# Graph attention on one core: every partition holds 64 neighbouring rows

## The chip, the cores and the metric

The kernel runs on one core of one Trainium2 chip. The metric is device time in microseconds (us). The kernel before took 872.26 us (median of three runs, 870.12 to 872.88).

## The reference

The inputs are x (8192 x 128, float32), adj (8192 x 8192, int32, about four ones in a row) and a vector attn of 256 numbers.

```python
h = maximum(layernorm(x), 0)                 # rows of 128
s_i, s_j = h @ attn[:128], h @ attn[128:]
e = leaky_relu(s_i + s_j.T, 0.2) + where(adj > 0, 0, -1e9)
out = x + softmax(e, axis=1) @ h
```

adj is 268 MB, x and the output are 4.2 MB each. A row without a neighbour has the same -1e9 everywhere, so its weights follow from the scores of all 8192 rows.

## The kernel before, in words

The 8192 rows are cut into 64 tiles of 128 rows, one row for each partition; two tiles make a pair. `x_all` and `h_all` hold all of x and of h in the on-chip memory, as [128 partitions, 64 tiles, columns]. A row of h has 132 columns: 128 values, a one, s_j, s_i and the row's number plus one. Tile t holds rows 128 t to 128 t + 127 (`"(t p) d -> p t d"`), so neighbouring rows lie on neighbouring partitions.

*Head.* SP's queue loads x in four quarters of 16 tiles (L338), with attn after the first. VectorE takes the statistics (L584 to L603), ScalarE the relu (L527), VectorE both scores (L614, L619). GpSimd fills its constants (L375 to L419), then writes h to a table in DRAM, `h_table`, in eight parts, as the scores come (L425); line 0 of the table is the mean of h, and line r + 1 is row r.

*Stream.* SP loads adj in half tiles, 128 pieces of 16 KB each, into a ring of four places (L347); before a place is loaded again SP waits until ScalarE has signed it. ScalarE turns a half tile into signs of bfloat16 and counts the ones (L518). TensorE packs the eight chunks of 1024 columns into one number for each word (L1130), VectorE finds the largest words (L628) and from them the numbers of up to eight neighbours of a row; of a pair's 16 places four are shared, so 12 are gathered. GpSimd gathers 12 x 128 rows of the table by these numbers for each pair (L440), VectorE scores and mixes them two or more pairs later (L725 to L769), and SP stores the pair's output (L352), in order behind the loads of the ring.

*Lists.* Rows that have more neighbours than their places are put on a list of at most 128 for every 16 tiles (a segment) and are done with 16 gathers after their segment (L455, L851). Rows without neighbours and with extreme scores ("lonely") are picked at most four for a partition: `lone_at` holds the tile's number plus one, its eight largest are taken (L868), the row number is worked out from tile and partition (`lone_row`, L877), and after the stream all 8192 scores are weighed for them (L923 to L940).

*Extra pass.* At the end a loop over tiles and blocks of 256 columns serves rows that fit no list (L1056 on). Its counts come from the data; it runs one step at least. In a step SP loads a block of adj (L370), VectorE copies the block's s_j from `h_all` (L1064), TensorE spreads them over the partitions, VectorE and ScalarE make the weights, TensorE multiplies them with rows of `h_all` (L1226), and GpSimd stores the rows (L501).

All order is by hand: each engine's program is written out, with semaphores between them.

Of the kernel before, what the change touches and what calls it, by code (L numbers as in the profile page):

```python
# [5 lines left out]
def graph_attention_kernel(nc: bass.Bass, x: bass.AP, adj: bass.AP, attn: bass.AP, out: bass.AP):  # L6
    fp32, bf16, i32 = mybir.dt.float32, mybir.dt.bfloat16, mybir.dt.int32
    ALU = mybir.AluOpType
# [4 lines left out]
    P = 128  # L13
# [50 lines left out]
    x_t = x.rearrange("(t p) d -> p t d", p=P)  # L64
    out_t = out.rearrange("(t p) d -> p t d", p=P)
    adj_t = adj.rearrange("(t p) c -> t p c", p=P)

    ctx = ExitStack()
    with ctx:
# [128 lines left out]
        lone_key, lone_row, lone_si = end(LONE, fp32), end(LONE, fp32), end(LONE, fp32)  # L198
# [6 lines left out]
        lone_x, lone_out = end(D, fp32), end(D, fp32)  # L205
        assert taken[0] <= HALF
# [92 lines left out]
        far_masked_out = sem("far_masked_out")  # L299
        far_own_ready = sem("far_own_ready")  # L300
# [25 lines left out]
        LONE_HOT = 9  # L326
# [9 lines left out]
        def _(sp):  # L336
# [29 lines left out]
            with sp.Fori(0, tiles) as t:  # L366
                with sp.Fori(0, parts) as c:
                    sp.wait_ge(far_masked_out, DC * t + c + 1)
                    sp.sem_inc(sp_passed, 1)
                    sp.dma_start(far_adj, adj_t[ds(t, 1), :, ds(c * DW, DW)].rearrange("o p w -> (o p) w")) \  # L370
                        .then_inc(far_adj_in, 16)

        @block.gpsimd
        def _(pool):
# [33 lines left out]
            nc.gpsimd.iota(row_far[:, :], pattern=[[P, TILES]], base=int(FAR), channel_multiplier=1,  # L408
                           allow_small_or_imprecise_dtypes=True)
            nc.gpsimd.iota(h_all[:, :, ROW], pattern=[[P, TILES]], base=1, channel_multiplier=1,  # L410
# [10 lines left out]
            per = TILES // CHUNKS  # L421
# [8 lines left out]
            pool.wait_ge(table_out, 16 * (CHUNKS + 2))  # L430
# [145 lines left out]
        def _(dve):  # L576
# [282 lines left out]
            def lone_mark():  # L859
# [6 lines left out]
                nc.vector.tensor_tensor(lone_at, lonely, tile_no[:, :], ALU.mult).then_inc(lone, 1)  # L866
# [5 lines left out]
            def lone_compact():  # L872
# [4 lines left out]
                nc.vector.tensor_scalar(lone_row, top, float(P), h_all[:, 0, ROW:ROW + 1], ALU.mult, ALU.add) \  # L877
                    .then_inc(lone, 1)
                nc.vector.tensor_tensor(equal, tile_no[:, :].unsqueeze(1).broadcast_to([P, LONE, TILES]),
                                        top.unsqueeze(2).broadcast_to([P, LONE, TILES]), ALU.is_equal) \  # L880
                    .then_inc(lone, 1)
                dve.wait_ge(lone, n + 2)
                nc.vector.tensor_tensor(picks, equal, h_all[:, :, SI].unsqueeze(1).broadcast_to([P, LONE, TILES]),
                                        ALU.mult).then_inc(lone, 1)
                dve.wait_ge(lone, n + 3)
# [5 lines left out]
                dve.wait_ge(lone, n + 5)  # L891
                for k in range(LONE):
# [3 lines left out]
                dve.wait_ge(lone, n + 6)  # L896
                nc.vector.scalar_tensor_tensor(lone_many, lone_total[:, LONE:LONE + 1], float(N), lone_few,
                                               ALU.mult, ALU.add).then_inc(lone, 1)
                dve.wait_ge(lone, n + 7)
                nc.vector.tensor_scalar(lone_spill, lone_many, float(P), None, ALU.is_gt).then_inc(lone, 1)  # L900
                dve.wait_ge(lone, n + 8)
                nc.vector.tensor_scalar(lost, lonely, lone_spill[:, 0:1], None, ALU.mult).then_inc(lone, 1)

            def lone_bounds():
# [7 lines left out]
                nc.vector.scalar_tensor_tensor(lone_id, lone_rec, -float(P) - 1.0, lone_absent, ALU.add, ALU.add) \  # L912
# [142 lines left out]
            dve.sem_inc(far_masked_out, 1)  # L1055
            with dve.Fori(0, tiles) as t:  # L1056
                with dve.Fori(0, parts) as c:
# [6 lines left out]
                    nc.vector.tensor_scalar(far_sj[:, :], h_all[:, ds(c * DB, DB), SJ], 0.0, None, ALU.add) \  # L1064
# [18 lines left out]
                    dve.wait_ge(far_masked_out, DC * t + c + 2)  # L1083
# [11 lines left out]
                    dve.sem_inc(dve_passed, 1)  # L1095
# [10 lines left out]
        def _(pe):  # L1106
# [81 lines left out]
            pe.wait_ge(lone, LONE_MARK + 5)  # L1188
# [67 lines left out]
```

## Time and profile before

| what | value |
|---|---|
| median of three runs | 872.26 us |
| the profiled execution | 872.41 us |
| its span on the chip | 870.7 us |
| busy: TensorE / VectorE / ScalarE / GpSimd | 52 / 65 / 60 / 63% of the span |
| adj: 128 loads on SP's queue | median 18.8 us from issue to landing |
| output: 32 stores on SP's queue | median 18.4 us from issue to landing |
| DMA in all | 301.39 MB, mean 346 GB/s |

A row of busy time says how long an engine worked and not whether the end waited for it; that is read from the chain, from the waits, and from the bytes that the DMA engines moved in each stretch. A DMA share is the mean busy share of 16 DMA engines. "q1" is SP's queue, "q0" is GpSimd's.

### The profile page before, as it was taken

What the parts mean: (1) busy time and instruction counts of PE and PEld (TensorE: products, weight loads), DVE (VectorE), ACT (ScalarE), POOL (GpSimd) and SP (SyncE); (2) the same over time, 40 slices, a digit from 0 to 9 for tenths busy, and PEclk for the clock granted to TensorE, in tenths of its full rate; (3) what the DMA queues carried; (4) which work ended last, traced back from release to release, by engine and by line L of the source; (5) the groups of instructions that cost most, each with busy time, mean ns of one, the idle gap of its engine ahead of it and who ended that gap; (6) DMA issues with size and microseconds to landing.
All of it is one profiled execution on the core that took longest, in us unless ns stands there. A gap on an engine that the chain in (4) does not pass through costs nothing.

```text
span 870.7 us, 7065 instructions
## 1 busy us (share of the span) xinstructions
PE 457.0 (52%) x1605; PEld 200.7 (23%) x1633; DVE 564.4 (65%) x2273; ACT 525.4 (60%) x373; POOL 546.4 (63%) x516
## 2 busy tenths in 40 slices
PE   0784655616555645565665545656555365642701
PEld 0761212202111212121221212222222122222700
DVE  6699336655858457646566686666665677467992
ACT  1997566629666648676666657667675487630200
POOL 6012177756757777666677787666577777568821
PEclk9987868668878677768667767677877788665865
DMA  9789999989999999999999989999999899921100
GB/s 285 301 336 417 331 410 402 406 352 379 407 414 405 409 403 401 411 409 416 409 413 407 409 327 409 409 412 412 412 408 407 351 382 409 413 85 24 22 19 11
DMA packets 45482, 301.39 MB, mean 346 GB/s; under 512 B 10694, under 2 KB 20875, under 8 KB 29056
## 3 DMA queue, kind: packets, MB, share of 16 engines
q1 hardware_dynamic: 29536, 277.10, 79.2%
q0 software_dynamic: 15904, 23.84, 8.1%
q8 instruction: 13, 0.21, 0.1%
q14 instruction: 29, 0.24, 0.1%
HBM read 303.50 MB, written 8.91 MB: 359 GB/s over the span
## 4 chain that ended last, share of the span: by engine, by line
DMA 58%; DVE 13%; ACT 13%; issue 12%; PE 3%; POOL 0%; POOLq 0%; DVEq 0%; ACTq 0%; SPq 0%
DMA adj_ring<-in_adj_dram 57%; ACT sign_ring L518 10%; ACT h_all L527 3%; DVE mixed L769 2%; PE words L1130 2%; DVE adj_ring L928 1%; DVE adj_ring L932 1%; DVE adj_ring L923 1%; DVE cand L628 1%; DVE one_hot L584 1%; DMA x_all<-in_x_dram 1%; DVE codes L591 1%; DVE mixed_m L851 0%; DVE codes L644 0%; DMA out_dram<-adj_ring 0%
## 5 line engine op out<-in xcount | busy, mean ns | idle before, releaser
L518 ACT ACTIVATE sign_ring<-adj_ring,half_neg 128x4096 bf16<-128x4096 int32 x128 | 474.2, 3705 | 185.6 <-DMA adj_ring<-in_adj_dram 182.8
L440 POOL DMA_INDIRECT near<-h_table,near_id x384 | 430.4, 1121 | 213.6 <-issue 110.9
L1130 PE MATMUL words<-sign_ring,pack_w 128*128 128x512 bf16 x1003 | 350.5, 511 | 300.4 <-ACT sign_ring L518 296.2
L628 DVE MAX8 cand<-words 128x8 f32<-128x256 f32 x256 | 91.0, 417 | 230.2 <-PE words L1130 219.6
L1130 PEld LDWEIGHTS words<-sign_ring,pack_w 128*128 128x128 bf16 x1024 | 114.2, 121 | 532.7 <-ACT sign_ring L518 371.4
L769 DVE SCALAR_TENSOR_TENSOR mixed<-near,weight_n,mixed 128x128 f32<-128x128 f32 x448 | 120.2, 344 | 0.0
L455 POOL DMA_INDIRECT near_m<-h_table,id_m x64 | 79.6, 1243 | 19.5 <-issue 19.5
L1122 PE MATMUL words<-place,place_w 128*128 128x512 bf16 x121 | 46.3, 467 | 1.2 <-issue 1.0
L425 POOL DMA_DIRECT2D h_table<-h_all x8 | 7.4, 925 | 54.8 <-DVE h_all L619 54.8
L1112 PE MATMUL listing<-h_all 128*128 128x1 f32 x128 | 25.9, 338 | 29.2 <-ACT h_all L527 29.2
L556 ACT ACTIVATE adj_ring<-adj_ring 128x2048 f32<-128x2048 f32 x4 | 7.6, 1910 | 44.0 <-DVE adj_ring L932 44.0
L1112 PEld LDWEIGHTS listing<-h_all 128*128 128x128 f32 x128 | 25.7, 312 | 29.6 <-issue 27.0
L527 ACT ACTIVATE h_all<-x_all,codes 128x128 f32<-128x128 f32 x64 | 25.1, 480 | 4.7 <-DVE codes L603 4.7
L1149 PEld LDWEIGHTS listing<-cand,one_hot 128*128 128x128 f32 x128 | 25.3, 247 | 9.1 <-issue 4.5
L1199 PE MATMUL words<-h_all,adj_ring 128*128 128x129 f32 x128 | 19.0, 318 | 15.6 <-ACT adj_ring L556 15.6
L536 ACT ACTIVATE weight_m<-below_m 128x16 f32<-128x16 f32 x4 | 0.9, 215 | 39.8 <-DVE below_m L830 39.8
L769 DVE SCALAR_TENSOR_TENSOR mixed<-near,weight_n,x_all 128x128 f32<-128x128 f32 x64 | 19.9, 352 | 7.5 <-DMA out_dram<-mixed 6.4
L532 ACT ACTIVATE weight<-below 128x16 f32<-128x16 f32 x32 | 6.4, 201 | 29.6 <-DVE below L741 29.6
L518 ACT ACTIVATION_READ_ACCUMULATOR sign_ring<-adj_ring,half_neg 128x1 f32 x128 | 23.9, 187 | 0.0
L1149 PE MATMUL listing<-cand,one_hot 128*128 128x34 f32 x128 | 21.7, 301 | 0.8 <-DVE one_hot L717 0.6
L1199 PEld LDWEIGHTS words<-h_all,adj_ring 128*128 128x128 f32 x128 | 18.2, 231 | 16.3 <-ACT adj_ring L556 16.3
L644 DVE TENSOR_TENSOR codes<-cand_i,code_mask 128x512 int32<-128x512 int32 x32 | 21.9, 685 | 0.0
(213 smaller groups left out, 451.4 us busy)
## 6 DMA issues: line engine op xcount, KB each, us to landing
adj_ring<-in_adj_dram SPq DMA_DIRECT2D x128, 2048.0 KB, 18.8
near<-h_table,near_id POOLq DMA_INDIRECT x384, 6.5
h_table<-h_all POOLq DMA_DIRECT2D x8, 528.0 KB, 15.1
out_dram<-mixed SPq DMA_DIRECT2D x32, 128.0 KB, 18.4
near_m<-h_table,id_m POOLq DMA_INDIRECT x64, 6.3
mixed<-in_L_gnn_attn_dram SPq DMA_DIRECT2D x1, 128.0 KB, 6.2
adj_ring<-in_adj_dram SPq DMA_DIRECT2D x1, 128.0 KB, 2.2
x_all<-in_x_dram SPq DMA_DIRECT2D x4, 0.5 KB, 9.3
```

The lines of the kernel that those rows point to most:

```text
L440: pool.indirect_dma_start(out=near[:, p % RING, k, :], out_offset=None, in_=table, in_offset=bass.IndirectOffsetOnAxis(ap=near_id[:, p % I ...
L455: pool.indirect_dma_start(out=near_m[:, k, :], out_offset=None, in_=table, in_offset=bass.IndirectOffsetOnAxis(ap=id_m[:, k:k + 1], axis=0 ...
L518: nc.scalar.activation(sign_ring[:, n % 4, :], adj_ring[:, n % 4, :], ACT.Sign, bias=half_neg[:, :], accum_out=degree[:, t, h:h + 1]).then ...
L527: nc.scalar.activation(h_all[:, t, 0:D], x_all[:, t, :], ACT.Relu, bias=shift[:, t:t + 1], scale=rstd[:, t:t + 1]).then_inc(h_ready, 1)
L628: last = nc.vector.max(out=cand[:, p % 2, t % 2, 8 * q:8 * q + 8], in_=words[t % 3][:, q * PART:(q + 1) * PART])
L644: nc.vector.tensor_tensor(codes[:, :, :, :].rearrange("p a w c -> p (a w) c"), cand_i[:, :, :].rearrange("p a w -> p (a w)").unsqueeze(2). ...
L769: ins = nc.vector.scalar_tensor_tensor(acc, near[:, e, slot, 0:D], weight_n[:, a * own + k:a * own + k + 1], base, ALU.mult, ALU.add)
L1112: last = nc.tensor.matmul(listing[:, 0:1], h_all[:, t, 0:D], h_all[:, t, ONE:ONE + 1], start=(t == 0), stop=(t == TILES - 1))
L1122: nc.tensor.matmul(at[:, k * BANK:(k + 1) * BANK], place_w[:, :], place[:, k * BANK:(k + 1) * BANK], start=True, stop=False)
L1130: last = nc.tensor.matmul(at[:, k * BANK:(k + 1) * BANK], pack_w[:, c, :], sign_ring[:, n % 4, o + k * BANK:o + (k + 1) * BANK], start=Fal ...
L1149: last = nc.tensor.matmul(listing[:, 0:REC], one_hot[:, p % 2, a, :], cand[:, p % 2, a, :], start=(p % SEG == 0 and a == 0), stop=(p % SEG ...
L1199: last = nc.tensor.matmul(lone_sum, lone_p[:, t * P:(t + 1) * P], h_all[:, t, 0:ONE + 1], start=(t == 0), stop=(t == TILES - 1))
```

## The change

Row r now lies on partition r / 64 (rounded down), in tile r mod 64. So a partition holds 64 neighbouring rows: its piece of x, of the table and of a pair's output is one run in memory. The 128 adjacency rows of a tile are then rows t, 64 + t, 128 + t and so on, 64 x 32 KB = 2 MB apart. A piece of an adjacency load is 16 KB, as before. The table is written in four parts, by quarters of tiles. Row numbers are written accordingly, `lone_at` holds them directly (so `lone_row` falls away), and the extra pass, whose blocks of 256 columns no longer lie in two tiles of `h_all`, loads the block's rows of h from the table (`far_h`) on SP's queue, in front of its adjacency block; a new semaphore, `far_used`, holds the next load until the step has used both.

```diff
-    x_t = x.rearrange("(t p) d -> p t d", p=P)
-    out_t = out.rearrange("(t p) d -> p t d", p=P)
-    adj_t = adj.rearrange("(t p) c -> t p c", p=P)
+    x_t = x.rearrange("(p t) d -> p t d", p=P)
+    out_t = out.rearrange("(p t) d -> p t d", p=P)
+    adj_t = adj.rearrange("(p t) c -> t p c", p=P)
+    table_t = table[1:N + 1, :].rearrange("(p t) c -> p t c", p=P)
...
                 with sp.Fori(0, parts) as c:
-                    sp.wait_ge(far_masked_out, DC * t + c + 1)
+                    sp.wait_ge(far_used, DC * t + c + 1)
                     sp.sem_inc(sp_passed, 1)
+                    sp.dma_start(far_h, table[ds(c * DW + 1, DW), :].rearrange("(k q) c -> q k c", q=P)) \
+                        .then_inc(far_h_in, 16)
                     sp.dma_start(far_adj, adj_t[ds(t, 1), :, ds(c * DW, DW)].rearrange("o p w -> (o p) w")) \
                         .then_inc(far_adj_in, 16)
...
-            for c in range(CHUNKS):
-                pool.wait_ge(scores_ready, 2 * (c * per // XT) + 2)
-                at = 1 + c * WORDS
-                pool.dma_start(table[at:at + WORDS, :].rearrange("(t p) c -> p t c", p=P),
-                               h_all[:, c * per:(c + 1) * per, :]).then_inc(table_out, 16)
+            for c in range(XC):
+                pool.wait_ge(scores_ready, 2 * c + 2)
+                pool.dma_start(table_t[:, c * XT:(c + 1) * XT, :], h_all[:, c * XT:(c + 1) * XT, :]) \
+                    .then_inc(table_out, 16)
...
-                nc.vector.tensor_scalar(lone_row, top, float(P), h_all[:, 0, ROW:ROW + 1], ALU.mult, ALU.add) \
-                    .then_inc(lone, 1)
...
                     dve.wait_ge(far_free, DC * t + c + 1)
                     dve.sem_inc(dve_passed, 1)
-                    nc.vector.tensor_scalar(far_sj[:, :], h_all[:, ds(c * DB, DB), SJ], 0.0, None, ALU.add) \
+                    dve.wait_ge(far_h_in, 16 * DC * t + 16 * c + 16)
+                    dve.sem_inc(dve_passed, 1)
+                    nc.vector.tensor_scalar(far_sj[:, :], far_h[:, :, SJ], 0.0, None, ALU.add) \
                         .then_inc(far_own_ready, 1)
...
                         last = nc.tensor.matmul(
                             far_sum, far_pt[:, k * P:(k + 1) * P],
-                            h_all[:, ds(c * DB + k, 1), 0:ONE + 1].rearrange("p o d -> p (o d)"),
+                            far_h[:, k, 0:ONE + 1],
                             start=(k == 0), stop=(k == DB - 1))
```

## Rows read from the trace of the kernel before

**Rows 1.** The page: busy time of the engines, DMA tenths and GB/s in 40 slices

```profile
PE 457.0 (52%) x1605; PEld 200.7 (23%) x1633; DVE 564.4 (65%) x2273; ACT 525.4 (60%) x373; POOL 546.4 (63%) x516
...
DMA  9789999989999999999999989999999899921100
GB/s 285 301 336 417 331 410 402 406 352 379 407 414 405 409 403 401 411 409 416 409 413 407 409 327 409 409 412 412 412 408 407 351 382 409 413 85 24 22 19 11
```

**Rows 2.** The page: the chain that ended last, by line

```profile
DMA adj_ring<-in_adj_dram 57%; ACT sign_ring L518 10%; ACT h_all L527 3%; DVE mixed L769 2%; PE words L1130 2%; DVE adj_ring L928 1%; DVE adj_ring L932 1%; DVE adj_ring L923 1%; DVE cand L628 1%; DVE one_hot L584 1%; DMA x_all<-in_x_dram 1%; DVE codes L591 1%; DVE mixed_m L851 0%; DVE codes L644 0%; DMA out_dram<-adj_ring 0%
```

**Rows 3.** Windows: stretch, length, busy of five engines, PE clock, DMA share, GB/s

```profile
0.00:62.00 62.00, 32.35 (x149) 28.30 (x152) 45.13 (x115) 41.23 (x76) 18.56 (x51) 0.96 0.84 303
62.00:769.00 707.00, 393.07 (x1279) 145.53 (x1303) 448.79 (x1952) 470.91 (x285) 473.19 (x426) 0.75 0.99 397
769.00:871.00 102.00, 31.59 (x180) 26.83 (x179) 70.47 (x207) 13.27 (x14) 54.65 (x40) 0.62 0.09 20
```

**Rows 4.** The chain in order of time, head: start, length, what

```profile
0.89 6.18 DMA x_all<-in_x_dram
...
10.90 4.57 DVE codes L591
...
20.67 6.26 ACT h_all L527 x16
```

**Rows 5.** The timeline of ScalarE: its first signed half tile and the eighth

```profile
40.64 3.69 ACT L518 ACTIVATE sign_ring<-adj_ring,half_neg 128x4096 bf16<-128x4096 int32 x1
...
74.46 3.71 ACT L518 ACTIVATE sign_ring<-adj_ring,half_neg 128x4096 bf16<-128x4096 int32 x1 [0.97 <-DMA adj_ring<-in_adj_dram]
```

**Rows 6.** Waits, SP's queue and all engines: us in total, times, longest

```profile
SPq L347 <- ACT sign_ring L518: 675.1, 123, 28.0
...
ACT sign_ring L518 <- DMA adj_ring<-in_adj_dram: 182.8, 98, 5.4
```

**Rows 7.** The page: GpSimd's table writes, and the adjacency loads' size and landing

```profile
L425 POOL DMA_DIRECT2D h_table<-h_all x8 | 7.4, 925 | 54.8 <-DVE h_all L619 54.8
...
adj_ring<-in_adj_dram SPq DMA_DIRECT2D x128, 2048.0 KB, 18.8
```

**Rows 8.** DMA queues from 200 to 769 us: packets, MB, share; stores issued

```profile
q1 hardware_dynamic: 21688, 212.47, 91.5%
q0 software_dynamic: 11388, 15.18, 7.7%
...
out_dram<-mixed SPq DMA_DIRECT2D x27, 128.0 KB, 18.5
```

**Rows 9.** DMA queues from 0 to 12 us

```profile
q1 hardware_dynamic: 1451, 2.74, 81.4%
```

**Rows 10.** The timeline of SP: issue of x's last three quarters

```profile
3.52 7.97 SPq L338 DMA_DIRECT2D x_all<-in_x_dram  x3
```

**Rows 11.** DMA queues from 825 to 832 us, where one store runs

```profile
q1 hardware_dynamic: 272, 0.13, 6.5%
...
out_dram<-mixed SPq DMA_DIRECT2D x1, 128.0 KB, 1.8
```

**Rows 12.** The timeline: the last of GpSimd's fills

```profile
15.63 0.10 POOL L419 MEMSET fresh<- 128x1 f32 x1
```

**Rows 13.** DMA queues from 42 to 75 us

```profile
q0 software_dynamic: 630, 2.39, 19.2%
```

**Rows 14.** Chain and timeline of the tail: the lonely rows, the extra pass

```profile
787.58 0.26 DVE adj_ring L877
...
850.78 2.93 DMA out_dram<-adj_ring
...
851.30 0.38 SPq L370 DMA_DIRECT2D adj_ring<-in_adj_dram  x1
854.02 0.17 DVE L1064 TENSOR_SCALAR adj_ring<-h_all 128x2 f32 x1 [4.31 <-POOLq L496]
...
864.09 0.99 POOL L501 DMA_INDIRECT out_dram<-adj_ring  x1 [12.31 <-DVE adj_ring L1101]
```

More of the change, by code:

```diff
@@ L197, in graph_attention_kernel @@
         lone_here = end(4, bf16)
-        lone_key, lone_row, lone_si = end(LONE, fp32), end(LONE, fp32), end(LONE, fp32)
+        lone_key, lone_si = end(LONE, fp32), end(LONE, fp32)
         lone_eq, lone_pick = end(LONE * TILES, fp32), end(LONE * TILES, fp32)
@@ L205, in graph_attention_kernel @@
         lone_x, lone_out = end(D, fp32), end(D, fp32)
+        far_h = end(DB * COLS, fp32).rearrange("p (k c) -> p k c", k=DB)
         assert taken[0] <= HALF
@@ L299, in graph_attention_kernel @@
         far_masked_out = sem("far_masked_out")
+        far_h_in = sem("far_h_in")
+        far_used = sem("far_used")
         far_own_ready = sem("far_own_ready")
@@ L325, in graph_attention_kernel @@
         LONE_MARK = 4
-        LONE_HOT = 9
+        LONE_HOT = 8
         LONE_IDS = 5
@@ L876, in lone_compact @@
                 equal = lone_eq.rearrange("p (k t) -> p k t", k=LONE)
[L877 to L879 removed]
+                nc.vector.tensor_tensor(equal, h_all[:, :, ROW].unsqueeze(1).broadcast_to([P, LONE, TILES]),
                                         top.unsqueeze(2).broadcast_to([P, LONE, TILES]), ALU.is_equal) \
                     .then_inc(lone, 1)
[L882 removed]
+                dve.wait_ge(lone, n + 1)
                 nc.vector.tensor_tensor(picks, equal, h_all[:, :, SI].unsqueeze(1).broadcast_to([P, LONE, TILES]),
                                         ALU.mult).then_inc(lone, 1)
[L885 removed]
+                dve.wait_ge(lone, n + 2)
                 nc.vector.tensor_reduce(lone_si, picks, AX.X, ALU.add).then_inc(lone, 1)
@@ L895, in lone_compact @@
                 nc.vector.tensor_reduce(lone_few, lone_total[:, 0:LONE], AX.X, ALU.add).then_inc(lone, 1)
-                dve.wait_ge(lone, n + 6)
+                dve.wait_ge(lone, n + 5)
                 nc.vector.scalar_tensor_tensor(lone_many, lone_total[:, LONE:LONE + 1], float(N), lone_few,
                                                ALU.mult, ALU.add).then_inc(lone, 1)
+                dve.wait_ge(lone, n + 6)
+                nc.vector.tensor_scalar(lone_spill, lone_many, float(P), None, ALU.is_gt).then_inc(lone, 1)
                 dve.wait_ge(lone, n + 7)
-                nc.vector.tensor_scalar(lone_spill, lone_many, float(P), None, ALU.is_gt).then_inc(lone, 1)
-                dve.wait_ge(lone, n + 8)
                 nc.vector.tensor_scalar(lost, lonely, lone_spill[:, 0:1], None, ALU.mult).then_inc(lone, 1)
@@ L1054, in _ @@
             dve.wait_ge(sizing, SIZING)
[L1055 removed]
+            dve.sem_inc(far_used, 1)
             with dve.Fori(0, tiles) as t:
@@ L1192, in _ @@
             for k in range(LONE):
-                last = nc.tensor.matmul(lone_rec, lone_hot[:, k, :], lone_row[:, k:k + 1],
+                last = nc.tensor.matmul(lone_rec, lone_hot[:, k, :], lone_top[:, k:k + 1],
                                         start=(k == 0), stop=(k == LONE - 1))
```

19 lines of the change are left out of this document (9 added, 10 removed).

## The prediction

> **What bounds the kernel now.** I read the page's head first: every compute engine is busy for at most 65% of the span, while the line of DMA tenths stands at 9 in nearly every slice from the fourth to the thirty-fifth and the bytes stay near 410 GB/s [rows 1]. The chain says the same: 57% of it is one transfer, the adjacency matrix coming into its ring [rows 2]. The reader should then cut the run into stages [rows 3]: a head to 62 us, a stream from 62 to 769 us with a DMA share near 0.99, and a tail of 102 us with a share of 0.09.
>
> In the head the chain runs through one DMA of x, then VectorE, then ScalarE [rows 4]. ScalarE signs its first seven half tiles, from 40.64 us, without waiting for a load; the eighth, at 74.46 us, is the first that waits [rows 5]. From there SP and ScalarE hand four ring places round: SP waits 675 us in all for ScalarE to free a place, and ScalarE waits 183 us for the load that fills it [rows 6]. Each load takes 18.8 us to land although its 2,097 KB would pass in 5.1 us at 408 GB/s [rows 7]: three or four are queued at a time, so the 16 DMA engines never run dry, and anything that lengthens a piece adds to the span whole. Between 200 and 769 us queue 1 (adjacency, output) moved 212.47 MB in 91.5% of 569 us = 520.6 us, that is 408 GB/s; queue 0 (the gathers) moved 15.18 MB in 7.7% = 43.8 us, that is 346 GB/s [rows 8]. Together they fill 564 of 569 us, so the stream has about 1% of slack.
>
> **The change, part by part.** *x.* The same 4.19 MB, in pieces of 8 KB in place of 512 B. Up to 12 us queue 1 moved 2.74 MB in 81.4% of the time, 280 GB/s [rows 9]; all of x took 15.0 us at that rate and would take 10.3 at 408. SP spends 7.97 us to issue the last three quarters, which shorter lists cut too [rows 10]. None of it is worth more than the chain shows. The first quarter may land up to 1.8 us sooner (6.18 us against 4.4: 2.6 for 1.05 MB at 408 GB/s and the 1.8 that a small store takes to land in the quiet tail [rows 4, 11]), but VectorE then meets the 4.57 us stall of L591, which ends at 15.47 us, with GpSimd's row of fills, whose last one runs at 15.63 [rows 4, 12]. A quarter that comes sooner waits longer there. Adjacency loads that start 8 us sooner only fill a ring that ScalarE doesn't read before 40.64 us [rows 5]. Bounds: 0 to -1.8 us; I take 0, since the stall covers all of it; without it the 1.8 us would come through.
>
> *Table.* 4.33 MB in pieces of 8.4 KB, in place of rows of 528 B that travel as 4.2 KB. Queue 0 wrote at 2.39 MB in 19.2% of 33 us = 6.3 us, 377 GB/s [rows 13]: 11.5 us, 10.6 at 408. Four issues in place of eight shorten GpSimd's 7.4 us [rows 7], off the chain. I take -0.5 us, bounds 0 to -0.9.
>
> *Output.* A pair's store has 128 pieces of 1 KB for 256 of 512 B. Alone on the queue in the tail one store, 0.13 MB, took 6.5% of 7 us = 0.455 us, 288 GB/s [rows 11]. Of 32 stores 27 are issued between 200 and 769 us [rows 8]: 27 x 0.131 MB = 3.54 MB, 12.3 us at 288 GB/s and 8.7 at 408. A piece of 1 KB lies between: bounds 0 to -3.6, taken -1.8, the middle.
>
> *Tail.* L877, 0.26 us on the chain, goes [rows 14]; its successors keep their order. The extra pass at the end, one step here, first loads 256 rows of the table, on SP ahead of the last adjacency block. That block is issued from 851.30 us on, in 0.38; VectorE's new wait stands at L1064, which starts at 854.02, behind a store's 2.93 us on its way [rows 14]. The table load has as many pieces as an output store has now: as much to issue, and 1.8 us to land [rows 11]. So it is in by 853.5, and the block 0.4 us later. Both are covered; if the cover failed, everything queued on VectorE behind L1064 would start up to 0.4 us late, and PE's spread of the scores and the last store with it. Taken: -0.2 us in all, bounds -0.3 to +0.4.
>
> *Adjacency.* Bytes, pieces (128 of 16 KB each) and order of issue stay; only the distance between the rows of a tile grows, from 32 KB to 2 MB. The trace of before has no such load. From below: if memory doesn't care, 0 us, and no gain either, as pieces and engines are the same. From above: the slowest stream with a busy queue is x in the head, 280 GB/s. The loads that nothing covers are the eighth to the 128th, 121 x 2.097 MB = 253.7 MB: 622 us at 408 GB/s, 906 at 280, so +284 us. Between them stands the one traffic of this trace whose neighbouring pieces come from unrelated addresses, the gathers: 346 GB/s, so 733 us and +111. I take that row, because it is nearest in the property that changes (how far apart the rows of one DMA lie), and know that its pieces of 528 B explain part of its slowness.
>
> What speaks for a loss is the shape: 16 engines take a tile's rows side by side, all pieces are equally long and start together, and after the change the addresses that they read at one moment are equal in all low bits, where today a tile lies within 4 MB. What speaks against it: the stream never passes 417 GB/s in any slice [rows 1], as if the engines and not the memory set the rate, so memory may have room. I weigh the first more. The Trainium skill (DMA: Bandwidth & Descriptors, section Latency and other measured facts) has copies of 128 x 16 KiB tiles at 164 GB/s per direction with rows 2 MiB apart, against 214 at full rate, and says that padding the pitch by 4 KiB restores it. No row here has that pitch; by its ratio of 0.77 the loads would run at 313 GB/s, an estimate of 811 us and +189.
>
> **The sum.** +111 - 0.5 - 1.8 - 0.2 + 0 = +108.5 on a span of 870.7, so 979 us; outside the span the profiled run has 1.7 us more (872.41), which makes 981. The median of the runs shown, 872.26, is 0.15 below the profiled one; I say **981 us**.
>
> **The rivals.** *The pitch costs nothing.* Then only the small terms are left: -2.5 us, 870 us; with all of them at their best (-1.8 - 0.9 - 3.6 - 0.3) 865.8, with all at their worst 872.8. For it: the same 16 KB pieces, each read in one run, on the same queue, at a rate that looks like the engines' own. Against it: nothing in the trace reads rows so far apart. This is the side of faster or no change. The point from which it turns: 2.5 us on 622 is 0.4%, so a stream below 406 GB/s in place of 408 eats every gain of the longer pieces.
>
> *The pitch costs more than the gathers' rate.* Rows that share all low address bits serialise for good: the loads run at 280 GB/s or less, x's rate, +284 us, 1154 us. For it: with less than 1% of slack nothing would soften it. Against it: x's rate is that of 2 KB packets.
>
> *The new grouping overfills a list.* Rows with more neighbours than their own slots go to a list of 128 for every 16 tiles; what spills takes the pass at the end, of which one step lasts from 854.02 to 865.1, about 11 us [rows 14], and a spilled tile needs 32 steps, 350 us, for its own and for each earlier tile. Counted in the reference's own inputs, the fullest list has 119 rows before and 127 after: it fits by one row. Against it stands that count.
>
> *It doesn't do what it says.* x is loaded once in 4 MB out of 301 MB; long pieces there may be real and yet show nowhere. That is inside the first rival.
>
> **How the numbers follow.** A measurement of this kernel can tell 0.3%, 2.6 us, from no change. Forecast (a stream between about 300 and 400 GB/s): 0.52, 882 to 1094 us by the same 253.7 MB. No cost: 0.35, of which 0.21 end more than 2.6 us faster and 0.14 do not, as its middle, -2.5, lies on that border and x's term, if it comes through, carries it over. Heavier: 0.11. A spilled list: 0.02. Slower sums to 0.65. The forecast's own range is 882 to 1094; for 8 in 10 it must reach down to the no-cost case and may drop the heavy end: **866 to 1075**.
>
> **What would show it.** Right: the page's GB/s falls to about 350 in the slices of the stream while the DMA tenths stay at 9; queue 1's share divided by its bytes gives 346 GB/s or so between those times; the load's time to land grows from 18.8 to about 22 us; ScalarE's wait for the load grows well beyond 183 us; busy times of PE, ScalarE and VectorE stay. Wrong: queue 1 still at 408 GB/s, the tail and the head alike within 2 us. The small steps: x's first DMA shorter but L591 still ending near 15.5 us; the store's share in the tail below 0.455 us; L1064 starting within 0.4 us of the landing before it. If the end shows more than one step of the extra pass, the list has spilled and all else is moot.

## The result: slower by 0.8%, less than a tenth of the loss forecast

The changed kernel takes 879.47 us (nine runs, 877.61 to 881.84) against 872.49 us for the kernel before on the same chip: ratio 1.0083, interval 1.0070 to 1.0097. The forecast was 981 us in a range from 866 to 1075. The profiled execution took 881.1 us with a span of 879.4, that is 8.7 us more than the 870.7 of before. This one execution lies 1.6 us above its kernel's median; what follows explains its 8.7.

Lines have shifted: L523, L352, L596, L491, L506, L943, L1069, L1079 now stand for L518, L347, L591, L486, L501, L940, L1064, L1074 of before.

The page, after: the two DMA lines in 40 slices, the group of the table writes, and two rows of the DMA issues (KB each, median us to landing).

```profile
DMA  9599999999999999999999989999999999911100
GB/s 349 231 345 393 302 406 411 409 366 370 380 409 402 409 407 404 403 405 412 407 409 409 405 312 406 412 410 409 411 405 411 377 404 409 395 37 23 25 15 14
...
L430 POOL DMA_DIRECT2D h_table<-h_all x4 | 2.4, 600 | 58.5 <-DVE h_all L624 58.5
...
adj_ring<-in_adj_dram SPq DMA_DIRECT2D x128, 2048.0 KB, 18.8
...
x_all<-in_x_dram SPq DMA_DIRECT2D x4, 1024.0 KB, 9.5
```

The forecast wanted slices near 350; from the twelfth to the thirty-fifth they stand where they stood [rows 1], and a load lands after 18.8 us as before [rows 7]. The DMA queues of after from 200 to 769 us say the same (packets, MB, share of 16 engines):

```profile
q1 hardware_dynamic: 18067, 212.82, 92.2%
q0 software_dynamic: 11299, 15.07, 7.6%
```

Worked as in [rows 8], queue 1 moved 212.82 MB in 0.922 x 569 = 524.6 us, 406 GB/s in place of 408. So where does the time go? The windows of after (stretch, length; busy time of PE, PEld, DVE, ACT and POOL; clock, DMA share, GB/s):

```profile
62.00:112.00 50.00, 21.52 (x83) 8.52 (x83) 31.36 (x88) 30.21 (x17) 13.78 (x16) 0.77 1.00 352
112.00:180.00 68.00, 41.02 (x127) 14.95 (x131) 36.04 (x161) 47.72 (x30) 44.59 (x44) 0.73 1.01 409
207.00:769.00 562.00, 317.01 (x1021) 117.20 (x1039) 359.69 (x1607) 377.95 (x230) 396.16 (x348) 0.73 1.00 401
```

The same windows of before:

```profile
62.00:112.00 50.00, 27.26 (x101) 11.32 (x101) 35.12 (x103) 32.63 (x19) 9.78 (x11) 0.81 1.01 379
112.00:180.00 68.00, 40.62 (x118) 14.35 (x121) 31.76 (x146) 45.18 (x28) 51.26 (x52) 0.70 1.01 406
207.00:769.00 562.00, 316.28 (x1027) 116.67 (x1048) 362.41 (x1617) 378.72 (x232) 396.26 (x350) 0.75 0.99 400
```

In these windows both are full of DMA (share 0.99 to 1.01); between them, from 180 to 207 us, both pause in signing (share 0.86 before, 0.88 after). Only the first 50 us, in which GpSimd is busy for 10 to 14, move fewer bytes: 352 in place of 379 GB/s, 1.35 MB or two thirds of a half tile. Both kernels also have a short stop in these 50 us, at different times: before moves 187 GB/s from 99 to 106 us, after 133 from 90 to 98. Ahead of either stop, from 62 to 90 us, it is 412 GB/s before and 391 after. So the loss is slower loading and, in addition, a deeper stop; what the stop is shows in e9. ScalarE's timeline of after shows it half tile by half tile (start, length, in brackets the idle time before it):

```profile
70.05 3.71 ACT L523 ACTIVATE sign_ring<-adj_ring,half_neg 128x4096 bf16<-128x4096 int32 x1 [0.24 <-DMA adj_ring<-in_adj_dram]
...
77.44 3.71 ACT L523 ACTIVATE sign_ring<-adj_ring,half_neg 128x4096 bf16<-128x4096 int32 x1 [3.60 <-DMA adj_ring<-in_adj_dram]
...
95.91 3.71 ACT L523 ACTIVATE sign_ring<-adj_ring,half_neg 128x4096 bf16<-128x4096 int32 x1 [7.27 <-DMA adj_ring<-in_adj_dram]
```

The eighth starts 2.98 us later than in [rows 5], the tenth, which waits 7.27 us for its load over the stop, 8.78, and the thirteenth, when before has had its stop too, 4.34. After that the lag wanders between 1.8 and 6.0 and ends at 4.40: the last half tile is signed from 773.31 us on, in before from 768.91.

The tail holds the rest, where the forecast had seen cover. The timeline of after, from the last of the lonely rows' work to the last store's issue:

```profile
854.83 0.35 DVE L943 SCALAR_TENSOR_TENSOR adj_ring<-words,adj_ring 128x128 f32<-128x128 f32 x1
...
856.73 0.43 SPq L375 DMA_DIRECT2D adj_ring<-h_table  x1
857.39 0.36 SPq L377 DMA_DIRECT2D adj_ring<-in_adj_dram  x1
...
860.30 0.17 DVE L1069 TENSOR_SCALAR adj_ring<-adj_ring 128x2 f32<-128x2 f32 x1 [5.11 <-POOLq L501]
...
863.44 0.29 DVE L1079 TENSOR_SCALAR adj_ring<-adj_ring 128x256 f32<-128x256 int32 x1 [2.50 <-DMA adj_ring<-in_adj_dram]
...
872.48 0.99 POOL L506 DMA_INDIRECT out_dram<-adj_ring  x1 [15.22 <-DVE adj_ring L1106]
```

L1079 is the new late wait: VectorE stands 2.50 us for the small adjacency block, which has 128 pieces of 1 KB, now 2 MB apart. The chain of after gives its time on the way:

```profile
0.83 4.75 DMA x_all<-in_x_dram
...
9.42 6.05 DVE codes L596
...
857.39 5.91 DMA adj_ring<-in_adj_dram
```

So 8.7 us = 4.40 until the last half tile is signed + 1.07 from there to the last lonely row + 3.23 in the extra pass (from L943 to the end of the span: 24.57 us, in before 21.34).

### The profile page after: what moved, and what is told of

It reads as the page before. It is cut to its first block, busy times and chain, and to the rows that moved or that the text cites. A ratio compares the mean times of both kernels' runs of the same rounds, so it can differ in the third digit from the quotient of the medians.

```text
span 879.4 us, 7056 instructions
## 1 busy us (share of the span) xinstructions
PE 458.3 (52%) x1605; PEld 200.3 (23%) x1633; DVE 565.9 (64%) x2272; ACT 525.6 (60%) x373; POOL 544.3 (62%) x512
## 4 chain that ended last, share of the span: by engine, by line
DMA 59%; DVE 13%; issue 12%; ACT 12%; PE 2%; DVEq 0%; POOL 0%; SPq 0%; ACTq 0%; POOLq 0%
DMA adj_ring<-in_adj_dram 58%; ACT sign_ring L523 9%; ACT h_all L532 3%; DVE mixed L774 2%; PE words L1135 2%; DVE adj_ring L931 1%; DVE adj_ring L935 1%; DVE adj_ring L926 1%; DVE cand L633 1%; DVE one_hot L589 1%; DVE codes L596 1%; DMA x_all<-in_x_dram 1%; DVE mixed_m L856 0%; DVE codes L649 0%; DVE best L655 0%
## 5 line engine op out<-in xcount | busy, mean ns | idle before, releaser
L523 ACT ACTIVATE sign_ring<-adj_ring,half_neg 128x4096 bf16<-128x4096 int32 x128 | 474.2, 3705 | 191.1 <-DMA adj_ring<-in_adj_dram 191.1
L460 POOL DMA_INDIRECT near_m<-h_table,id_m x64 | 82.4, 1288 | 19.5 <-issue 19.5
L430 POOL DMA_DIRECT2D h_table<-h_all x4 | 2.4, 600 | 58.5 <-DVE h_all L624 58.5
L523 ACT ACTIVATION_READ_ACCUMULATOR sign_ring<-adj_ring,half_neg 128x1 f32 x128 | 23.9, 186 | 0.0
## 6 DMA issues: line engine op xcount, KB each, us to landing
adj_ring<-in_adj_dram SPq DMA_DIRECT2D x128, 2048.0 KB, 18.8
```

Of the source, the lines that this page charges most:

```text
L460: pool.indirect_dma_start(out=near_m[:, k, :], out_offset=None, in_=table, in_offset=bass.IndirectOffsetOnAxis(ap=id_m[:, k:k + 1], axis=0 ...
L523: nc.scalar.activation(sign_ring[:, n % 4, :], adj_ring[:, n % 4, :], ACT.Sign, bias=half_neg[:, :], accum_out=degree[:, t, h:h + 1]).then ...
```

## The experiments

All ratios are to the kernel before, run beside it on the same chip. Its median was 872.4 to 873.9 us on each of them. "The first chip" is that of the result above; its number is not known, so it may be one of the later five: 12 (e1 to e4), 4 (e5 to e8), 8 (e9 to e11), 2 (e12 to e15) and 11 (e16 to e18). The words "far rows" mean adjacency rows 2 MB apart, "near rows" 32 KB apart.

**Is it the distance?** Theory A: the distance of the rows costs, in the stream and in the extra pass's block. Its rival B lays the loss elsewhere in the change. Three kernels on one chip. The first undoes the distance alone in the changed kernel; the second does the distance alone in the kernel before, with x, table and output as they were; the third keeps the whole change and lets the two loads of the extra pass's step go earlier:

```diff
 e1_near_rows, against after
-    adj_t = adj.rearrange("(p t) c -> t p c", p=P)
+    adj_t = adj.rearrange("(t p) c -> t p c", p=P)
 e2_far_rows, against before
-    adj_t = adj.rearrange("(t p) c -> t p c", p=P)
+    adj_t = adj.rearrange("(p t) c -> t p c", p=P)
 e3_early_block, against after
+            dve.wait_ge(sizes_ready, 2)
+            dve.sem_inc(far_used, 1)
             score_deep(SEGS - 1)
...
-            dve.sem_inc(far_used, 1)
```

> The changed kernel with the adjacency rows of a tile 32 KB apart again; x, table, output and extra pass stay as changed. Its tiles then mix adjacency of one set of rows with scores of another, so its output is not the reference's; the amount of work is the same. Theory A (the distance of 2 MB costs time, in the stream and in the extra pass's block): the 4.4 us that the stream ended late go, and the block lands about 2.2 us after its issue, which gives 2.5 us back; 879.5 becomes 871 to 873.5, perhaps a little under the kernel before by what the longer pieces save. Theory B (the loss comes from the new stores, table parts, head order or the table load of the extra pass): 877 to 880.

> The kernel before with nothing changed but the adjacency rows, 2 MB apart; again adjacency of one set of rows meets scores of another, so the output is not the reference's. Theory A: the stream ends 3 to 5 us later than before, and the extra pass's block, which lands 6 us after its issue, ends 2 to 3 us too late for its reader: 872.5 becomes 877 to 880. Theory B: 872 to 873.5.

> The changed kernel with the extra pass's two loads released some 7 us earlier, as soon as its counts are known, so that both land before the wait for the lonely rows' store ends. If the 2.9 us that the pass got longer are the two loads landing late (both theories), 879.5 becomes 876 to 877 and VectorE no longer waits for the block. If the store in front of the pass is slower by itself, less comes back, 878 to 879.

Near rows: 871.61 us, 0.9993 [0.9985, 1.0002]. Far rows alone: 887.49 us, 1.0178 [1.0164, 1.0192], more than theory A had. Early block: 873.23 us, 1.0011 [0.9999, 1.0023], some 3 us less than expected. The first windows of e1 and e2, and the latter's tail:

```profile
62.00:112.00 50.00, 28.62 (x103) 11.25 (x103) 31.90 (x90) 33.00 (x19) 15.52 (x18) 0.71 1.01 381
```

```profile
62.00:112.00 50.00, 23.81 (x85) 9.12 (x84) 31.22 (x88) 26.78 (x16) 4.64 (x6) 0.77 1.02 324
112.00:180.00 68.00, 38.21 (x110) 14.31 (x114) 31.97 (x144) 44.20 (x26) 49.56 (x47) 0.65 1.00 380
207.00:769.00 562.00, 321.38 (x1035) 119.46 (x1057) 360.46 (x1600) 382.86 (x233) 398.39 (x352) 0.74 1.00 401
```

```profile
861.97 0.38 SPq L370 DMA_DIRECT2D adj_ring<-in_adj_dram  x1
...
868.01 0.17 DVE L1064 TENSOR_SCALAR adj_ring<-h_all 128x2 f32 x1 [7.63 <-POOLq L496]
```

With near rows the start is back at 381 GB/s and the pass at 21.41 us; with far rows alone both losses are there, the pass at 24.67 us though it loads nothing from the table. The 380 GB/s of e2 from 112 to 180 us hold its stop, which falls there (from 110 to 118 us); from 118 us on it moves 405 GB/s, before 406. In e2 the lonely rows' store, on its way beside the block, takes 6.26 us in place of 2.93 [rows 14], so L1064 starts late and the block's own landing is hidden behind it; that the block slows the store is a reading, not a test. In the changed kernel L1069 is 0.8 us later than [rows 14] relative to the last lonely row and L1079 waits the rest. B falls: the loss comes with the far rows.

In e3 the two loads of the pass's step are let go before the last list of far neighbours is scored, since the sizes are known and nothing else uses their places. Its timeline:

```profile
846.29 0.36 SPq L377 DMA_DIRECT2D adj_ring<-in_adj_dram  x1
...
850.48 0.35 DVE L943 SCALAR_TENSOR_TENSOR adj_ring<-words,adj_ring 128x128 f32<-128x128 f32 x1
...
854.58 0.17 DVE L1070 TENSOR_SCALAR adj_ring<-adj_ring 128x2 f32<-128x2 f32 x1 [3.75 <-POOLq L501]
...
855.16 0.29 DVE L1080 TENSOR_SCALAR adj_ring<-adj_ring 128x256 f32<-128x256 int32 x1
```

The block is issued 4.2 us ahead of the last lonely row (L943), L1080 no longer waits, and the pass takes 20.72 us, 0.6 under before. With the 21.41 of e1, which has the table load too, that puts the pass's 3.23 us down to the far block that is issued late. But e3 is 8.2 us shorter than after's profiled run, and only 3.9 of that is the pass; the rest is the stream. Here the last half tile was signed from 768.82 us on, not 773.31. The edit doesn't touch the stream. At the thirteenth half tile the lag was 3.2 us, and by the last one it was made up. So the same stream can end some 4 us apart in two profiled runs; whether the run or the chip does it, e3 can't say.

**The loads by themselves.** Loads and nothing else: 24 half tiles through a ring of three, near and then far, then one at a time at four distances, then blocks of 1 KB pieces.

```diff
+                sp.dma_start(near_q[:, i % 3, :], near_rows[i // 2, :, (i % 2) * HALF:(i % 2 + 1) * HALF]) \
...
+                sp.dma_start(far_q[:, i % 3, :], far_rows[i // 2, :, (i % 2) * HALF:(i % 2 + 1) * HALF]) \
...
+                sp.dma_start(alone_2m[:, :], far_rows[40 + i // 2, :, (i % 2) * HALF:(i % 2 + 1) * HALF]) \
```

> A kernel of loads alone, without the reference's computation (its output is not the reference's): 24 half tiles queued three deep at rows 32 KB apart, the same at 2 MB; then half tiles one at a time, each issued after the one before has landed, at 32 KB, 256 KB, 1 MB and 2 MB; then 12 blocks of 1 KB pieces one at a time at 32 KB and at 2 MB. Theory A1 (2 MB slows every load): queued loads at 2 MB run at 400 GB/s or less against 408. Theory A2 (it slows only engines that start together, and queued ones drift apart): queued loads are alike within 1%, one at a time the 2 MB loads take 5% or more longer than those at 32 KB, and the small blocks about 6 us against 2.2. Theory B: all pairs alike.

Windows of e4, near and then far, both queued three deep (here the columns are length, GpSimd's busy time, clock, share, GB/s):

```profile
2.00:120.00 118.00, 0.00 (x0) 1.00 1.00 425
...
122.00:246.00 124.00, 0.00 (x0) 1.00 1.00 401
```

The page of e4, DMA issues (times, KB each, median us to landing):

```profile
alone_32k<-in_adj_dram SPq DMA_DIRECT2D x12, 2048.0 KB, 7.2
...
alone_2m<-in_adj_dram SPq DMA_DIRECT2D x12, 2048.0 KB, 7.9
...
small_32k<-in_adj_dram SPq DMA_DIRECT2D x12, 128.0 KB, 2.0
```

And the small block at 2 MB, from the DMA view of its stretch:

```profile
small_2m<-in_adj_dram SPq DMA_DIRECT2D x11, 128.0 KB, 5.4
```

At 256 KB a lone load took 7.3 us, at 1 MB 7.9. The distance costs 6% of queued 16 KB pieces, 0.7 us of a lone load, and 3.4 us of a block of 1 KB pieces. Its 5.4 us come close to the 5.91 of the block in the pass.

Again loads alone, 32 half tiles through a ring of four, near and far, and then both with 96 gathers of 128 rows beside them, on another chip:

```diff
+            stream(near_q, near_in, near_rows, 0, 0)
+            stream(far_q, far_in, far_rows, 0, 0)
+            sp.sem_inc(phase, 1)
+            stream(near_q, near_in, near_rows, 20, LOADS)
...
+                    pool.indirect_dma_start(
+                        out=rows[:, k, :], out_offset=None, in_=x,
```

> Loads alone, four queued, without the reference's computation (its output is not the reference's): 32 half tiles at rows 32 KB apart, 32 at 2 MB, then the same two again with GpSimd gathering rows of x beside them, as in the stream. Theory F (gathers hide the distance: beside them a load is slowed so much anyway that rows 2 MB apart add nothing): alone 425 against 395 to 410 GB/s on queue 1, beside gathers both alike within 1%. Theory G (the distance costs about 6% in every queued stream, and the kernel's stream escapes only because ScalarE or VectorE set its pace): beside gathers, too, the loads at 2 MB are 4 to 7% slower.

Windows of e11: near alone, far alone, near beside gathers, far beside gathers.

```profile
5.00:135.00 130.00, 0.00 (x0) 1.00 1.01 429
165.00:310.00 145.00, 0.00 (x0) 1.00 1.00 383
345.00:470.00 125.00, 90.63 (x91) 1.00 1.01 404
525.00:650.00 125.00, 91.60 (x92) 1.00 1.01 404
```

Alone the far loads run at 0.89 of the near ones; beside gathers the two are equal to the digit. That is also what the windows of after and of e2 show: a loss at the start, none where gathers run. It does not hold for every run, as e10 and e12 will show, and why the gathers hide it here, no run shows.

**What else is in the changed kernel?** Far rows alone (e2) lost 15 us, the whole change 7: something in it gives half back. Theory C: the table's long pieces collide less with far loads than its rows of 528 B; its rival D gives the table's form no part in it. e6 adds the four long table parts to e2. e5 is the changed kernel again, on the same chip as e6.

```diff
 e6_long_table, against e2_far_rows
-            for c in range(CHUNKS):
...
+            table_t = table[1:N + 1, :].rearrange("(p t) c -> p t c", p=P)
+            for c in range(XC):
+                pool.wait_ge(scores_ready, 2 * c + 2)
+                pool.dma_start(table_t[:, c * XT:(c + 1) * XT, :], h_all[:, c * XT:(c + 1) * XT, :]) \
+                    .then_inc(table_out, 16)
```

> The changed kernel, unaltered, beside the kernel before on one chip, as the reference for the other runs: 877 to 881 if the first measurement holds. If it comes out at 875 to 877, the part of the gain of the earlier block (6.2 us, where the pass itself got 3.9 shorter) that no row explains lies in how the stream varies from run to run.

> The kernel before with the adjacency rows 2 MB apart and, in addition, the table written in four parts of 8.4 KB pieces as in the changed kernel (adjacency and table of one set of rows meet scores of another, so the output is not the reference's). The first of the two changes alone gave 887.5, its stream 12 us late from the twelfth load on. Theory C (the loss around the table's writing depends on how the writes lie in memory: long pieces collide less with rows 2 MB apart): about 880, stream 4 to 5 us late. Theory D (the long pieces of x and the output, or the earlier loads, are what makes the changed kernel's loss smaller): 886 to 888.

e5: 876.05 us, 1.0042 [1.0028, 1.0056], less than the first measurement; e6: 877.85 us, 1.0053 [1.0037, 1.0068]. In e5 the last half tile is signed only 0.49 us later than before, and the pass takes 24.37 us in place of 21.34: nearly all of the loss is the pass. With the long table alone far rows cost little more than the whole change. But e2 had run on another chip, so both were later run on one:

> The kernel before with only the adjacency rows 2 MB apart, again (output not the reference's, as in the first run of it, which gave 887.5 on another chip than the run with the long table pieces). Theory C (short table pieces beside loads at 2 MB are the dearer case): 885 to 889, and 8 us or more above the next run. Theory H: within 3 us of the next run.

> The kernel before with rows 2 MB apart and the table in long pieces, again (877.85 last time; output not the reference's). Theory C: 876 to 880. Theory H: within 3 us of the run ahead of it.

e14: 913.33 us, 1.0449 [1.0430, 1.0468]; e15: 901.22 us, 1.0319 [1.0302, 1.0336]. Both lie far above the ranges expected, which were taken from other chips. Their difference is what C asked for: the table's form is worth 12 us on this chip, so C holds and D falls. How its writes meet the far loads no run shows. It is a gain that only far rows have to give: with near rows (e1) the long pieces of x, table and output together are worth 0.0007, inside the interval.

Theory E says that the start is slow with far rows even where no table is written in it. In e7 and e8 the table is filled during the head from a tile of zeros, so the gathers fetch zeros in place of h; only the distance differs between the two.

```diff
 e7_early_table_far (e8_early_table_near without the first change), against before
-    adj_t = adj.rearrange("(t p) c -> t p c", p=P)
+    adj_t = adj.rearrange("(p t) c -> t p c", p=P)
...
-                pool.wait_ge(scores_ready, 2 * (c * per // XT) + 2)
...
-                               h_all[:, c * per:(c + 1) * per, :]).then_inc(table_out, 16)
+                               near_m[:, 0:per, :]).then_inc(table_out, 16)
```

> The kernel before with the adjacency rows 2 MB apart, and the table filled with zeros in the head, before ScalarE reads any adjacency, in place of h during the first loads of the stream (so the gathered rows are zeros and the output is not the reference's). Theory C and its like (writes of the table beside loads at 2 MB cost the 12 us): the stream ends at most 2 us later than in the next run, its counterpart, and the time is about 3.5 us above it, for the block of the extra pass. Theory E (the loads of the start are slow because few are queued, whatever is written beside them): the stream ends 8 to 12 us later than its counterpart's.

> The counterpart: the kernel before, rows 32 KB apart, with the table filled with zeros in the head as in the run ahead of this (output not the reference's). Theories C and E alike: the writes leave the start of the stream, 1 to 3 us less than the kernel before, 869 to 872.

e7: 878.16 us, 1.0051 [1.0033, 1.0069]; e8: 865.98 us, 0.9918 [0.9903, 0.9933], 3 us under its expected range; 12.2 us between them. Windows of e7, then of e8:

```profile
62.00:112.00 50.00, 25.35 (x89) 9.56 (x88) 31.59 (x88) 27.19 (x16) 12.76 (x14) 0.74 1.00 323
```

```profile
62.00:112.00 50.00, 26.77 (x104) 10.71 (x105) 35.43 (x105) 34.26 (x21) 19.32 (x20) 0.79 1.01 374
```

With no table traffic there but the one line of the mean, the far start is still 51 GB/s slower, and ScalarE is 12 us behind at the twenty-fifth half tile. So far loads are slow in the start by themselves (E holds), and table rows of 528 B make it worse (C).

**A stop in the stream.** From 99 to 106 us the kernel before moves only 187 GB/s:

```profile
99.00:106.00 7.00, 4.31 (x13) 1.40 (x12) 0.00 (x0) 3.80 (x2) 0.55 (x1) 0.74 1.09 187
```

It then writes the mean of h to the table, 128 pieces of 4 B from 128 partitions. e9 sums the mean as one row on one partition, so that it goes out in one piece; e10 puts this and the early block into the changed kernel.

```diff
 e9_mean_row, against before
-        h_mean = sb("h_mean", [P, 1], fp32)
+        h_mean = sb("h_mean", [1, D], fp32)
...
-            pool.dma_start(table[0:1, 0:D].rearrange("o d -> d o"), h_mean[:, :]).then_inc(table_out, 16)
+            pool.dma_start(table[0:1, 0:D], h_mean[:, :]).then_inc(table_out, 16)
...
-                    last = nc.tensor.matmul(listing[:, 0:1], h_all[:, t, 0:D], h_all[:, t, ONE:ONE + 1],
+                    last = nc.tensor.matmul(listing[0:1, 0:D], h_all[:, t, ONE:ONE + 1], h_all[:, t, 0:D],
```

> The kernel before with the mean of h summed into one row on one partition, in place of a column on 128, so that its line of the table is written as one piece of 512 B and not as 128 pieces of 4 B. In every run so far the loads in flight when these small pieces are written take up to 5 to 7 us for 16 KB, and the stream stands still for 5 to 6 us before the first gather. If the small pieces are the cause: 872.5 becomes 866 to 868. If the stop comes from the gathers' start or from something else at that place: 871.5 to 873.

> The changed kernel with the earlier block and the mean as a row. If the small pieces are the cause of the stop: the stream gets 4 to 6 us shorter and, with the 3 to 4 us of the earlier block, 876 to 879 becomes 867 to 871; it stays 2 to 4 us above the kernel before with the same edit, because the loads at the start of the stream are still slow at rows 2 MB apart. If not: 872 to 874.

e9: 867.34 us, 0.9938 [0.9922, 0.9953]. That is faster than both kernels. The same window of e9:

```profile
99.00:106.00 7.00, 4.41 (x13) 1.43 (x12) 0.00 (x0) 4.16 (x3) 2.89 (x3) 0.74 1.01 431
```

e10, on the same chip, missed its 867 to 871: 889.2 us, 1.0195 [1.0176, 1.0214], where two gains had been put together. Its pass is short (20.69 us). Its start, without the stop, is at 381 GB/s where e9 with near rows has 415, and the long stream is slower too:

```profile
207.00:769.00 562.00, 318.55 (x1001) 117.97 (x1019) 350.90 (x1561) 368.70 (x223) 389.93 (x344) 0.72 1.00 392
```

**The edit or the chip?** Theory H: the price of far rows differs from chip to chip. Its rival J: the stop at 99 us staggers the 16 engines, and without it they go on in step and collide. The changed kernel, which has the stop, and e10, which hasn't, on a third chip; later the changed kernel on one more. No edits, so no diffs.

> The changed kernel unaltered, third measurement (1.0083 and 1.0042 of the kernel before so far). Theory H (what the distance costs differs from chip to chip, through where the matrix lies in memory): on a chip where the next run is again near 889, this one is well above 880 too. Theory J (the stop at the small pieces throws the engines out of step, and only out of step do loads at 2 MB run like near ones): 875 to 881 here, while the next run stays near 889.

> The changed kernel with the earlier block and the mean as a row, again (889.2 last time, its stream at 395 to 400 GB/s from the thirtieth load on). Theory J: 886 to 891 on any chip, and at least 8 us above the changed kernel beside it. Theory H: 866 to 871, if the last chip was the cause and this one is like those before; or near 889 with the changed kernel near 893.

> The changed kernel unaltered, as the reference for the next run on the same chip; so far 1.0083, 1.0042 and 1.0306 of the kernel before on three chips. Between 875 and 901.

e12: 899.91 us, 1.0306 [1.0289, 1.0323]; e13: 889.35 us, 1.0192 [1.0169, 1.0215]; e17: 898.93 us, 1.0307 [1.0276, 1.0338]. Windows of e12:

```profile
62.00:112.00 50.00, 25.09 (x89) 9.51 (x87) 31.51 (x88) 27.64 (x17) 13.63 (x16) 0.74 0.98 339
...
207.00:769.00 562.00, 316.56 (x1016) 115.86 (x1016) 351.10 (x1569) 368.09 (x225) 386.25 (x342) 0.74 1.00 391
```

On this chip e13 is 10.6 us faster than e12, about what its two edits are worth by themselves (3.9 of the pass, 5.5 of the stop), so e10's miss is not theirs. J falls: the kernel with the stop loses all along the stream as well, from 3.3 us at the twenty-ninth half tile to 21.1 at the 125th. H holds in so far as one and the same kernel stands at 1.0083, 1.0042, 1.0306 and 1.0307 in four measurements, the last three on chips 4, 2 and 11, while the kernel before stays within 0.2%. On the first chip and on that of e5 the window from 207 to 769 us is as fast as before (401 and 402 GB/s), on that of e12 and e17 it is 391 and 393. What differs, the chip or the place that the matrix was given in memory, is open, and so is why gathers hide the distance in e11, while e10, on the very chip of e11, loses in its long stream.

**Is it distance, or equal low address bits?** Theory K: pieces read at one moment collide because their addresses differ by a large power of two; its rival L says that being far apart is enough. Loads alone at 32 KB, 2 MB, and 2 MB less 28 KB; and the kernel before with half tiles at that odd pitch.

```diff
 e16_probe_odd
+    ODD = 63 * N + 1024
+    odd = adj.rearrange("r c -> (r c)")[0:P * ODD].rearrange("(p w) -> p w", p=P)
...
+                    sp.dma_start(ring[:, i % DEPTH, :], views[v](i, HALF)).then_inc(s[i % DEPTH], 16)
 e18_odd_pitch, against before
-                    sp.dma_start(adj_ring[:, s, :], adj_t[2 * p + s // 2, :, (s % 2) * HALF:(s % 2 + 1) * HALF]) \
+                    at = (2 * p + s // 2) % 63 * N + (s % 2) * HALF
+                    sp.dma_start(adj_ring[:, s, :], adj_odd[:, at:at + HALF]) \
```

> Loads alone, without the reference's computation (its output is not the reference's): 32 half tiles queued four deep with rows 32 KB apart, 2 MB apart, and 2 MB less 28 KB apart (63 rows and 4 KB); then 8 half tiles one at a time and 8 blocks of 1 KB pieces one at a time for each of the three. Theory K (equal low bits of the addresses cost the time, not the distance as such): the third kind runs like the first, 425 GB/s queued, 7.2 us one at a time, 2.0 us for a small block, against 380 to 400 GB/s, 7.9 and 5.4 at 2 MB. Theory L (any such distance costs): the third runs like the second.

> The kernel before with its adjacency half tiles taken 2 MB less 28 KB apart (runs of 16 KB out of the same matrix that are not the rows of the tiles, so the output is not the reference's; as many ones as before). Theory K: within 2 us of the kernel before. Theory L: 887 or more, as with rows 2 MB apart and nothing else changed (887.5 and 913.3 on two chips).

Windows of e16 at the three pitches:

```profile
5.00:150.00 145.00, 0.00 (x0) 1.00 1.01 429
170.00:330.00 160.00, 0.00 (x0) 1.00 1.01 388
345.00:475.00 130.00, 0.00 (x0) 1.00 1.01 429
```

Lone half tiles took 7.3, 8.0 and 7.2 us, small blocks 2.0, 5.7 and 2.1. The odd pitch is as far and costs nothing. In the kernel, whose extra pass kept its near block, it gave 870.64 us, 0.9970 [0.9959, 0.9981], with 400 GB/s from 207 to 769 us, on the chip where the changed kernel stood at 1.0307. So it is not the distance: K holds, in that the 2 MB pitch costs and one 28 KB shorter doesn't. The pitches of 32 and 256 KB are powers of two as well and cost 0.1 us of a lone load at most (e4), so not every power of two does; which address bits matter these runs don't show. That e18 ends 2.4 us under before, where at most 2 either way were expected, stays unexplained. The Trainium skill (DMA: Bandwidth & Descriptors, section Latency and other measured facts) says that padding a pitch by a few KiB restored the full rate of copies. No run here has that padding; the pitch 28 KB shorter agrees, with 429 GB/s. The ratio of 0.77, worked out in the prediction from figures of the Trainium skill, is for copies; these loads alone stood at 0.94, 0.89 and 0.90 on three chips, and at 1.00 beside gathers.

## Why the prediction was right in its direction and wrong in its size

**What bounds the kernel: held.** The stream is full of DMA in both kernels, and on the first chip what the loads lose at the start comes out at the end (4.34 us at the thirteenth half tile, 4.40 at the last). It need not: in e3 and e5 lags of 3.2 and 3.6 us had shrunk to nothing and 0.5, which stays unexplained.

**Adjacency: the step that failed.** Taken were +111 us, from the gathers' 346 GB/s; measured +4.4 on the first chip and 22.6 on that of e12, by the start of the last half tile. The term took its price from a row that shares one property (unrelated addresses) and differs in another (pieces of 528 B against 16 KB). Pieces as far apart at e16's odd pitch cost nothing: 429 GB/s. The gathers' rate therefore says nothing about distance, and what the text noted as "part of its slowness" was no measure of this load at all. The argument beside it, that equal low bits cost time, is borne out (e1, e2, e16, e18), but for 16 KB pieces with nothing else running the cost is 6 to 11% of the rate. In the changed kernel it was 7% from 62 to 112 us (352 for 379 GB/s; on the chip of e12 11%, 339) and from nothing to 2% in the long stream (401 and 391 for 400).

**The rival "costs nothing"** had given the point from which it turns, 406 GB/s. The long stream of after stands just there, on the first chip; what went beyond it are the start and the pass, which that rival didn't look at one by one.

**The pass: the cover that failed.** Taken were -0.2 us, at worst +0.4, measured +3.23. The table load in front was sized, by a store of 1 KB pieces that lie together, and the block behind it was left at its old landing, though its pieces move 2 MB apart like every adjacency load: the text applied the distance to the large loads alone. The block lands in 5.91 us in place of 2.2, and L1079 waits for it. e3 takes it away: there the block is issued 4.2 us ahead of the last lonely row, in after 2.6 behind it. On the chip of e5 nearly all of the loss is this term, which the forecast had as a gain: that the direction was right there is luck.

**Small terms: their rows held, their gain did not come.** x landed in 4.75 us (4.4 said), and L596 still ended at 15.47 as said; SP issued the last three quarters of x in 1.65 us in place of 7.97. The table's rate from 42 to 75 us rose from 377 to 396 GB/s. A lone output store now takes 4.8% of 8 us, 0.384 us in place of 0.455, so 27 save 1.9 (1.8 said). The DMA queue 1 of after, from 830 to 838 us:

```profile
q1 hardware_dynamic: 144, 0.13, 4.8%
```

e1, which has these and not the distance, is within 0.1% of before: a saving of 2.5 us forecast, 0.6 found, with an interval that reaches from 1.3 gained to 0.2 lost. Where the rest went is open.

**What would show it.** The load's landing (22 us said) stayed at 18.8. ScalarE's wait for the load went from 182.8 to 191.1 us, in waits of after (us in total, times, longest):

```profile
SPq L352 <- ACT sign_ring L523: 692.8, 124, 38.9
...
ACT sign_ring L523 <- DMA adj_ring<-in_adj_dram: 191.1, 101, 7.3
```

The sum grew by 8.3 us, where the forecast had it well beyond 183, and the longest wait, the one over the stop, from 5.4 to 7.3.

**The time** lies between the forecast's own 882 to 1094 and the 865.8 to 872.8 of the rival without a cost. The stated range holds it only because it was stretched down to that rival.

## What to carry to other kernels

Before regrouping rows over partitions, work out the pitch that every load of the kernel then has, the small ones at the end too: at 2 MB queued pieces of 16 KB lost a little and a block of 1 KB pieces took nearly three times as long, while a pitch 28 KB off lost nothing. A bound should come from a row with the same piece size as the step, since the price of the address pattern itself depends on the size. When a result hangs on addresses, one chip is one sample: the same kernel lost 0.4% on one and 3.1% on two others. Two short stretches are compared only when the same events fall into both: the stop lies at 99 us before, at 90 after and at 110 in e2.

## What the runs showed that was not expected

- 128 pieces of 4 B, written from 128 partitions into one line of the table, hold up the whole stream: 187 GB/s over 7 us, 431 with one piece (e9). It is worth 5.5 us of the kernel before (867.34 against 872.8) and has nothing to do with the change.
- The price of equal low bits is larger for small pieces: 2.0 us to 5.4 or 5.7 for a block of 1 KB pieces (x 2.7 to 2.9), 7.2 to 7.9 for one of 16 KB (x 1.1).
